# An embedding kernel in which SyncE fetches part of the table rows one by one beside GpSimd's gathers

**Profiler page.** How to read it: one execution, slowest core, us unless ns; L and a number is a source line. 1 busy time by engine, 2 the same in 40 slices (tenths; PEclk the granted TensorE clock), 3 DMA queues, 4 the chain that set the end, 5 groups by cost and what they waited for, 6 DMA issues and landing times.

```text
span 166.4 us, 1718 instructions
## 1 busy us (share of the span) xinstructions
PE 109.2 (66%) x572; PEld 86.6 (52%) x572; DVE 54.8 (33%) x217; ACT 41.3 (25%) x157; POOL 98.4 (59%) x108
## 2 busy tenths in 40 slices
PE   3976761777659729647879359347654809927993
PEld 1234550666558628525778248236444708917781
DVE  2611105611265016161523116524307006342420
ACT  3320004400224015041203015402204005142642
POOL 1777745777377647755777557577727745756000
PEclk9997555555555896975557955975997895996999
DMA  3411210211111202211112102112111110211000
GB/s 86 168 47 47 63 47 16 63 47 49 35 47 47 62 17 61 53 32 47 51 47 61 49 16 62 33 51 58 52 32 47 47 47 18 62 52 32 16 0 0
DMA packets 3940, 7.78 MB, mean 47 GB/s; under 512 B 1998, under 2 KB 1998, under 8 KB 3932
## 3 DMA queue, kind: packets, MB, share of 16 engines
q0 software_dynamic: 3328, 6.82, 15.6%
q1 hardware_dynamic: 578, 0.82, 1.6%
q10 hardware_dynamic: 26, 0.04, 0.1%
HBM read 7.67 MB, written 0.00 MB: 46 GB/s over the span
## 4 chain that ended last, share of the span: by engine, by line
PE 26%; POOL 20%; another core or an unknown queue 20%; issue 15%; DMA 8%; ACT 7%; DVE 3%
POOL rows L232 19%; PE products L416 11%; DMA rows<-table,row_index 7%; PE rows_T L401 6%; ACT pairs L180 6%; PE rows_T L386 2%; PE top_ps L448 2%; PE products L429 2%; DMA first_raw<-first_index_base 1%; DVE fields L275 1%; PE top_ps L459 1%; DVE pairs L180 1%; PE top_ps L386 1%; PE top_ps L466 1%
## 5 line engine op out<-in xcount | busy, mean ns | idle before, releaser
L232 POOL DMA_INDIRECT rows<-table,row_index x103 | 97.1, 943 | 51.7 <-issue 25.9
L401 PE MATMUL rows_T<-w,rows 128*128 128x128 f32 x104 | 37.9, 382 | 34.5 <-DMA rows<-table,row_index 30.8
L180 ACT COPY pairs<-products 32x56 f32<-32x56 f32 x124 | 30.0, 242 | 81.4 <-remote 29.6
L416 PE MATMUL products<-fields 128*128 128x104 f32 x240 | 47.9, 366 | 3.3 <-DVE fields L275 3.3
L416 PEld LDWEIGHTS products<-fields 128*128 128x128 f32 x240 | 45.1, 280 | 6.0 <-DVE fields L275 4.3
L275 DVE COPY fields<-rows_T 128x494 f32<-128x494 f32 (+9 forms) x86 | 22.6, 313 | 76.5 <-PE rows_T L401 45.1
L401 PEld LDWEIGHTS rows_T<-w,rows 128*128 128x128 f32 x104 | 18.9, 185 | 47.2 <-DMA rows<-table,row_index 41.1
L180 DVE COPY pairs<-products 32x56 f32<-32x56 f32 x116 | 27.9, 240 | 24.9 <-PE products L416 8.0
L386 PE MATMUL rows_T<-w 128*128 128x128 f32 x68 | 17.4, 351 | 0.0
L386 PEld LDWEIGHTS rows_T<-w 128*128 128x128 f32 x68 | 15.1, 273 | 0.0
L459 PE MATMUL top_ps<-top,w 128*64 128x128 f32 x8 | 2.0, 335 | 13.6 <-ACT top L326 9.0
(11 more groups left out here) (26 smaller groups left out, 23.4 us busy)
## 6 DMA issues: line engine op xcount, KB each, us to landing
rows<-table,row_index POOLq DMA_INDIRECT x103, 2.5
wp<-pair_weights SPq DMA_DIRECT2D x1, 448.0 KB
w<-weights SPq DMA_DIRECT2D x1, 291.5 KB
raw<-index_base SPq DMA_DIRECT2D x1, 58.5 KB, 1.9
db<-dense_bw ACTq DMA_DIRECT2D x1, 39.0 KB
first_raw<-first_index_base SPq DMA_DIRECT2D x1, 1.0 KB, 2.1
rows<-table,first_index POOLq DMA_INDIRECT x1
out<-probs SPq DMA_DIRECT2D x1, 2.0 KB
```

Source lines behind the costliest of these rows:

```text
L180: last = copy(dst[SLOT * j:SLOT * (j + 1), h, s, 0:g1 - g0], src[SLOT * s:SLOT * (s + 1), s, g0:g1])
L232: nc.gpsimd.indirect_dma_start(rows[:, c, :], None, table, bass.IndirectOffsetOnAxis(row_index[:, group, k:k + 1], 0)).then_inc(gathered[c ...
L401: nc.tensor.transpose(block_T, rows[:, c, :], w[:, IDENT:IDENT + P]).then_inc(transposed, 1)
L416: ins = nc.tensor.matmul(products[h][:, col:col + n], four, four[:, :, 1:1 + SPARSE], start=True, stop=True)
```

**Timings so far.**

| what | value |
|---|---|
| measured times, three runs | 167.39, 170.12, 170.46 us; median 170.12 |
| the profiled execution: its own time, its span | 168.18 us, 166.4 us |
| mean granted TensorE clock | 0.744 of full speed |
| TensorE matmul, weight load busy | 109.2 us, 86.6 us |
| GpSimd busy | 98.4 us, 108 instructions |
| VectorE, ScalarE busy | 54.8 us, 41.3 us |
| gathers, L232 | 103 of mean 943 ns; idle before them 51.7 us |
| time from issue to landing of a gather (median) | 2.5 us |

**Reference program.**

```python
h = relu(dense_x @ bw1 + bb1)
x_bottom = relu(h @ bw2 + bb2)                       # [512, 128]
sparse_embs = emb_tables[field_idx, sparse_x]        # [512, 26, 128] float32, 13312 rows of 512 bytes
combined = concatenate([x_bottom[:, None, :], sparse_embs], axis=1)
interactions = einsum('bfd,bgd->bfg', combined, combined)
x_int = interactions[:, rows, cols]                  # the 351 pairs above the diagonal
t = relu(concatenate([x_bottom, x_int], -1) @ tw1 + tb1)
t = relu(t @ tw2 + tb2)
out = sigmoid(t @ tw3 + tb3)
```

**Modification.** SyncE takes over all 128 rows of block 72 (the eighth block of the sixth of eight groups) and rows 32 to 127 of block 100 (the tenth block of the last group). It loads their 224 indices into registers, 32 at a time, and issues one DMA for each row of 512 bytes. GpSimd leaves block 72 out and gathers only rows 0 to 31 of block 100. The indices come by a fifth load of SyncE, and VectorE clips them with three operations on one partition, ahead of its memsets. GpSimd's wait counts its own gathers, so it still runs as many of them ahead of TensorE.

```diff
+SYNC_WHOLE, SYNC_PART = 5 * GROUP_CHUNKS + 7, (GROUPS - 1) * GROUP_CHUNKS + 9
+PART_ROWS, SYNC_LOAD = 32, 32
+SYNC_ROWS = 2 * P - PART_ROWS
...
             sp.dma_start(wp[:, :, :], pair_weights).then_inc(pair_weights_loaded, 16)
+            sp.dma_start(sync_raw[:, :, :], sync_index_base).then_inc(sync_index_loaded, 16)
+            sp.wait_ge(sync_index_ready, 1)
+            for n, p in enumerate(range(0, SYNC_ROWS, SYNC_LOAD)):
+                _, table_rows = nc.values_load_multi_w_load_instructions(
+                    sync_index[0:1, p:p + SYNC_LOAD], engines=[mybir.EngineType.SP],
+                    min_val=0, max_val=SPARSE * VOCAB - 1,
+                    skip_runtime_bounds_check_because="VectorE clips each index to its field's rows")
+                c, first = (SYNC_WHOLE, p) if p < P else (SYNC_PART, p - P + PART_ROWS)
+                for r, row in enumerate(table_rows):
+                    sp.dma_start(rows[first + r:first + r + 1, c, :],
+                                 table[bass.ds(row, 1), :]).then_inc(fetched[c], 16)
             sp.wait_ge(probs_ready, len(HEADS))
...
-            for c in range(1, GROUPS * GROUP_CHUNKS):
+            chunks = [c for c in range(GROUPS * GROUP_CHUNKS) if c != SYNC_WHOLE]
+            for n, c in enumerate(chunks):
+                if c == 0:
+                    continue
                 group, k = divmod(c, GROUP_CHUNKS)
                 if c < 3:
                     pool.wait_ge(index_ready, c)
-                if c >= 2 * LEAD:
-                    pool.wait_ge(transposed, c - LEAD + 1)
+                if n >= 2 * LEAD:
+                    pool.wait_ge(transposed, chunks[n - LEAD] + 1)
+                used = PART_ROWS if c == SYNC_PART else P
                 nc.gpsimd.indirect_dma_start(
-                    rows[:, c, :], None, table,
-                    bass.IndirectOffsetOnAxis(row_index[:, group, k:k + 1], 0)
+                    rows[0:used, c, :], None, table,
+                    bass.IndirectOffsetOnAxis(row_index[0:used, group, k:k + 1], 0)
                 ).then_inc(gathered[c], 16)
...
             make_indices(1, GROUPS, 2)
+            dve.wait_ge(sync_index_loaded, 16)
+            nc.vector.tensor_scalar(sync_wrap[:, :], sync_raw[:, 0, :], 0.0, float(VOCAB),
+                                    ALU.is_lt, ALU.mult).then_inc(sync_wrap_done, 1)
...
             nc.vector.memset(fields[:, :, SPARSE + 1:SLOT], 0.0)
...
-                    pe.wait_ge(gathered[c], 16)
+                    if c == SYNC_WHOLE:
+                        pe.wait_ge(fetched[c], 16 * P)
+                    else:
+                        pe.wait_ge(gathered[c], 16)
+                    if c == SYNC_PART:
+                        pe.wait_ge(fetched[c], 16 * (P - PART_ROWS))
```

More of the change, by code:

```diff
@@ L101, with dlrm @@
 WEIGHTS = TB3 + 1
-def dlrm(nc, first_index_base, index_base, dense_bw1, weights, pair_weights, table, out):
+def dlrm(nc, first_index_base, index_base, sync_index_base, dense_bw1, weights, pair_weights, table, out):
     fp32, i32, u32 = mybir.dt.float32, mybir.dt.int32, mybir.dt.uint32
@@ L132, in dlrm @@
         row_index = sb("row_index", [P, GROUPS, GROUP_CHUNKS], u32)
+        sync_raw = sb("sync_raw", [1, 2, SYNC_ROWS], i32)
+        sync_wrap = sb("sync_wrap", [1, SYNC_ROWS], i32)
+        sync_wrapped = sb("sync_wrapped", [1, SYNC_ROWS], i32)
+        sync_index = sb("sync_index", [1, SYNC_ROWS], i32)
         db = sb("db", [DENSE, BATCH + HID])
@@ L150, in dlrm @@
         index_ready = sem("index_ready")
+        fetched = {c: sem(f"fetched{c}") for c in (SYNC_WHOLE, SYNC_PART)}
+        sync_index_loaded, sync_index_ready = sem("sync_index_loaded"), sem("sync_index_ready")
+        sync_wrap_done, sync_wrapped_done = sem("sync_wrap_done"), sem("sync_wrapped_done")
         hidden_made, hidden_ready = sem("hidden_made"), sem("hidden_ready")
@@ L263, in _ @@
             make_indices(1, GROUPS, 2)
+            dve.wait_ge(sync_index_loaded, 16)
+            nc.vector.tensor_scalar(sync_wrap[:, :], sync_raw[:, 0, :], 0.0, float(VOCAB),
+                                    ALU.is_lt, ALU.mult).then_inc(sync_wrap_done, 1)
+            dve.wait_ge(sync_wrap_done, 1)
+            nc.vector.scalar_tensor_tensor(sync_wrapped[:, :], sync_raw[:, 0, :], float(VOCAB - 1),
+                                           sync_wrap[:, :], ALU.min, ALU.add).then_inc(sync_wrapped_done, 1)
+            dve.wait_ge(sync_wrapped_done, 1)
+            nc.vector.scalar_tensor_tensor(sync_index[:, :], sync_wrapped[:, :], 0.0, sync_raw[:, 1, :],
+                                           ALU.max, ALU.add).then_inc(sync_index_ready, 1)
             nc.vector.memset(fields[:, :, SPARSE + 1:SLOT], 0.0)
@@ L561 @@
         "index_base": np.ascontiguousarray(np.concatenate([index, base], axis=1)),
+        "sync_index_base": np.ascontiguousarray(np.stack([
+            np.concatenate([index[:, SYNC_WHOLE], index[PART_ROWS:, SYNC_PART]]),
+            np.concatenate([base[:, SYNC_WHOLE % GROUP_CHUNKS], base[PART_ROWS:, SYNC_PART % GROUP_CHUNKS]])]))[None],
         "dense_bw1": np.ascontiguousarray(np.concatenate([np.asarray(r_dense_x).T, np.asarray(L0_rec_bw1)], axis=1)),
```

**Effect.** Run time went up by 19.0%.

| | before | after |
|---|---|---|
| median of 10 runs each | 169.57 us (167.39 to 172.22) | 203.62 us (199.71 to 207.24) |
| ratio, 95% interval | | 1.190 (1.183 to 1.198) |
| profiled span | 166.4 us | 205.5 us |

The kernel became 19% slower. The forecast was 169.0 us in a range of 165.5 to 173.0. Executions of one kernel spread by some per cent whatever the kernel does, so the ratio takes the fast ones of each kernel alone, and the profiled execution of the changed kernel (207.26 us) was a slow one.

The account below looks back on a forecast made before the run. The prediction took GpSimd to set the pace where the change acts. From 170.1 us it took 1.25 for the gather left out and added 0.2 for VectorE's later start, giving 169.0 us, range 165.5 to 173.0.

Parts of the forecast that it names:

- Each gather costs GpSimd 1.25 us, so one less is worth 1.25 us.: GpSimd's queue: leaving out the gather at 107.15 lets everything GpSimd does later start 1.25 us sooner.
- The shortened gather is worth nothing.: Gather at 147.44, cut to 32 rows: counted 0, as TensorE is 5 us behind there after VectorE's copy.
- SyncE takes 0.5 us a row, register loads included, so all rows are out near 122 us, in time.: SyncE's 224 transfers: 0.5 us a row, estimated from two issues, ending near 122 us, in time.
- The limits that the prediction set for itself: SyncE from about 10 us: 128 rows before 109 us if under 0.78 us each, 224 before 154.8 if under 0.65.
- The way to a slower kernel: 0.85 us a row, about 179 us.: SyncE at 0.85 us a row: block 72 complete at 119 us, not 109; slower by over 2% had chance 0.18.
- VectorE's later start costs at most 0.3 us (0.2 in the sum).: VectorE's three small operations, about 0.25 us each, wait for a load under a gather run: at most 0.3 us.

**Why the prediction was wrong.**

**The main cause.** The kernel became 34 us longer because SyncE sends its 224 single-row transfers too slowly for the deadlines of the two blocks. It needs 0.80 us a row, register loads included, most of them while GpSimd's gathers run. The last row was issued at 189.5 us, and TensorE stood 17.4 us for block 72 and 23.8 us for block 100. With SyncE fetching 128 rows for block 72 alone the kernel took 178.5 us against 172.9 before (169.5 to 175.8), and with the same number for block 100, which is used late, 171.6 us without any wait. So the cost is the lateness, and what else the change does stays below 2%.

**Term by term.**

- *Each gather costs GpSimd 1.25 us, so one less is worth 1.25 us.* The cost is right: 0.94 us busy and 0.30 us between, in the trace after as before. The worth was not seen: with one whole block given to SyncE in time, the kernel took 171.6 us beside 172.9, inside the spread of the runs, and the shortest runs of the two were 170.2 and 169.5.
- *The shortened gather is worth nothing.* It was 0.87 us instead of 0.94, so there was nothing to win anyway. But this looked only at what GpSimd saves. The same block's other 96 rows were the larger loss: with them given back to GpSimd the kernel took 178.5 us instead of 203.6.
- *SyncE takes 0.5 us a row, register loads included, so all rows are out near 122 us, in time.* This is the step that failed. The last row went out at 189.5 us. The step rested on the spacing of two plain loads at the start of the kernel, 0.72 us apart with one of them 0.43 us long, at a time when no gather was in flight. For such a time it was about right: with no gathers a row took 0.42 us, and 0.47 with the loads (106.25 / 224). Beside the gathers it took 0.75 us, and 0.80 with the loads. The limits that the prediction set for itself, 0.78 us a row for block 72 and 0.65 for block 100, were the right comparison. The average of 0.80 over all 224 rows missed the second. The first was missed by more than that average tells: block 72's rows took (127.86 - 9.64) / 128 = 0.92 us each, as the first 32 of them took 1.21 us each beside a dense run of gathers.
- *The way to a slower kernel: 0.85 us a row, about 179 us.* The mechanism named there is the one that happened, and it was given too little weight. Its size was wrong as well. It counted block 72's lateness in full and left block 100's out, though by its own 0.85 us a row the last row would leave near 10 + 224 x 0.85 = 200 us, 45 us after block 100 is wanted. In the runs block 72's wait of 15.8 us, alone, cost 6 to 9 us, and block 100's cost about 25.
- *VectorE's later start costs at most 0.3 us (0.2 in the sum).* No run can show so little: the kernel with all of these operations, and no late row, was within 2% of the one before.

**What slows SyncE.** With all of GpSimd's gathers but the first taken out and all other engines at work, 224 rows went out in 106 us instead of 180. With gathers of 32 rows, a quarter of the bytes, they still took 189 us. So it is the gathers under way, not the bytes they move: each costs SyncE about 0.75 to 0.84 us, an estimate from these three times over the 98 gathers that start meanwhile. The Trainium skill, "DMA: Bandwidth & Descriptors", section "Issuing engines are not separate DMA queues", says that transfers of all issuing engines run on the same DMA engines and interleave. The runs agree that one stream slows the other. But waiting in the DMA engines' queues can't be all of it: they were only 10 to 18% busy while SyncE was slow, register instructions were slow as well, and one slow piece of SyncE's time in the changed kernel, from 117.46 to 118.15 us, fell where the DMA engines moved nothing, by the profile's view of that stretch:

```profile
DMA packets 0, 0.00 MB, mean 0 GB/s; under 512 B 0, under 2 KB 0, under 8 KB 0
```

Whether SyncE is held by GpSimd's work on the gathers, by their completion or by something in SyncE's own sequencer stays open.

**What to carry to other kernels.**

A stream of small transfers that is moved to an idle queue has a deadline for each of its parts. Take its rate from a stretch in which the other queue is as busy as it will be, work out when the last transfer of each part is done, and leave room, as the rate varies: here it was 0.41 to 1.21 us a row from one batch to the next. If the stream is too slow for its deadlines, give it the part that is used last and no more rows than fit. Here a late part in mid-kernel was made up in part (6 to 9 us lost of a wait of 15.8), and one near the end added its whole wait. The gain, here one gather of 1.25 us and not to be seen in the runs, is small against what one missed deadline costs.

**What the hardware showed that was not expected.**

- A transfer of one 512-byte row takes SyncE 0.41 us when no gather is under way, but 1.21 us a row in the batch beside the densest run of gathers, though the DMA engines were 18% busy there.
- In the slow stretches SyncE's time goes in pieces of about 0.70 us, and not only at the transfers but at register instructions as well. Of the changed kernel, the shortest, median and longest of one of them (the MOVE of each row) in ns, and the pieces of the chain on either side of the point where SyncE gets fast. With no gathers the same MOVE took 29 to 37 ns.

```profile
L236 SPq MOVE rows<-table x224: 2/29/1389, 9.6 to 189.4; - x112
...
115.32 0.70 SPq L236
...
116.04 0.71 SPq L236
116.75 0.70 issue
...
117.46 0.69 issue
...
118.29 0.23 SPq L236
118.51 0.05 issue
```

  GpSimd's last gather before its long wait started at 115.24 us and was busy until 116.2. SyncE got fast at 118.2, 2.9 us after that start; a gather lands 2.5 us after its issue (median). After two other gathers with a pause behind them, started at 22.46 and 164.75, SyncE got fast 3.7 and 1.9 us after the start. So the slowness outlasts GpSimd's own busy time each time, by 1.0 to 2.7 us, and isn't tied to one fixed delay.
- A gather of 32 rows keeps GpSimd busy for 0.87 us and one of 128 rows for 0.94. Cutting rows out of a gather saves GpSimd next to nothing; leaving a gather out saves it 1.25 us.
